# Two graph attention layers on one core: the loops over pairs of graphs written out on three engines

**Profile.** The page is one execution under the profiler, slowest core; times in us unless marked ns, Lnnn a source line. Parts: engine busy times, 40 slices in busy tenths (PEclk is TensorE's granted clock), DMA queues, the critical chain, the costliest instruction groups (busy, mean ns, idle before and its releaser), DMA issues.

```text
span 3203.8 us, 107615 instructions
## 1 busy us (share of the span) xinstructions
PE 3146.7 (98%) x35716; PEld 2778.7 (87%) x35716; DVE 2694.4 (84%) x6152; ACT 2707.9 (85%) x3854; POOL 640.5 (20%) x1480
## 2 busy tenths in 40 slices
PE   8999999999999978999999999999999999999999
PEld 7999999998999967888888888888888888888888
DVE  7877777777777747999999998999998999999998
ACT  7777777777777748999999998999998999999998
POOL 5444444444444210000000000000000000000000
PEclk9999999999999989999999999999999999999999
DMA  7856656565656533232232232132132132132211
GB/s 252 249 184 198 192 184 192 188 197 175 196 183 198 179 102 88 70 86 68 64 83 74 62 87 68 54 94 68 60 95 61 60 93 68 54 88 75 61 54 39
DMA packets 374665, 372.11 MB, mean 116 GB/s; under 512 B 45952, under 2 KB 339584, under 8 KB 358016
## 3 DMA queue, kind: packets, MB, share of 16 engines
q1 hardware_dynamic: 374400, 368.76, 38.7%
HBM read 284.69 MB, written 83.89 MB: 115 GB/s over the span
## 4 chain that ended last, share of the span: by engine, by line
PE 61%; SPq 1%; issue 1%; ACT 0%; DVE 0%; DMA 0%; POOLq 0%; POOL 0%; DVEq 0%
PE l_ring_ L1754 29%; PE l_scores_ L1743 15%; PE l_av_ L1771 15%; PE l_ring_ L1785 1%; PE l_ring_ L1779 0%; SPq L1623 0%; SPq L1616 0%; DMA l_q_<-kept_stacks 0%; ACT l_t_ L1857 0%; DVE l_t_ L1912 0%; SPq L1643 0%; SPq L1654 0%; ACT l_pt_ L1862 0%; SPq L1631 0%; SPq L2039 0%
## 5 line engine op out<-in xcount | busy, mean ns | idle before, releaser
L1912 DVE CUSTOM_DVE_ANT_0 l_t_<-l_scores_,l_mask_ 128x1024 f32<-128x1024 f32 x1024 | 1220.7, 1220 | 126.5 <-PE l_ring_ L1754 48.1
L1754 PE MATMUL l_ring_<-c_ident,l_t_ 128*128 128x128 f32 x8192 | 1107.5, 276 | 8.4 <-issue 6.6
L1754 PEld LDWEIGHTS l_ring_<-c_ident,l_t_ 128*128 128x128 f32 x8192 | 942.1, 141 | 183.3 <-issue 60.4
L1857 ACT ACTIVATE l_t_<-l_t_,l_neg_max_ 128x2048 f32<-128x2048 f32 x512 | 1027.9, 2008 | 70.6 <-DVE l_neg_max_ L1918 55.4
L1862 ACT ACTIVATE l_pt_<-l_ring_ 128x512 f32<-128x512 f32 x1536 | 828.9, 593 | 95.6 <-PE l_ring_ L1754 95.4
L1743 PE MATMUL l_scores_<-l_keys_,l_q_ 96*128 96x512 f32 x2048 | 721.1, 440 | 22.4 <-DMA l_keys_<-kept_stacks 18.1
L450 PE MATMUL l_av_<-l_xv_,l_pt_ 128*128 128x128 f32 x4096 | 520.0, 275 | 0.0
L1771 PE MATMUL l_av_<-l_pt_,l_v_ 128*32 128x128 f32 x16384 | 501.9, 275 | 0.2 <-issue 0.2
L450 PEld LDWEIGHTS l_av_<-l_xv_,l_pt_ 128*128 128x128 f32 x4096 | 487.7, 192 | 0.0
L1771 PEld LDWEIGHTS l_av_<-l_pt_,l_v_ 128*32 128x32 f32 x16384 | 433.0, 110 | 59.4 <-issue 59.1
L549 ACT ACTIVATE l_pt_<-l_blocks_ 128x512 f32<-128x512 f32 x512 | 292.0, 596 | 178.0 <-PE l_blocks_ L436 176.8
(11 more groups left out here) (85 smaller groups left out, 2149.7 us busy)
## 6 DMA issues: line engine op xcount, KB each, us to landing
l_adj_<-adj SPq DMA_DIRECT2D x128, 1024.0 KB, 5.2
l_mask_<-kept_mask SPq DMA_DIRECT2D x128, 512.0 KB, 3.3
kept_stacks<-l_qk_ SPq DMA_DIRECT2D x384, 128.0 KB, 1.9
l_q_<-kept_stacks SPq DMA_DIRECT2D x1536, 16.0 KB, 1.7
l_keys_<-kept_stacks SPq DMA_DIRECT2D x96, 256.0 KB, 4.3
kept_x1v<-l_x1v_ SPq DMA_DIRECT2D x128, 128.0 KB, 1.7
l_xv_<-x SPq DMA_DIRECT2D x32, 256.0 KB, 5.7
kept_mask<-l_mask_ SPq DMA_DIRECT2D x16, 512.0 KB, 6.9
```

The source lines that it names most:

```text
L1754: last = nc.tensor.transpose(bank((h, g))[:, k * P:(k + 1) * P], t[:, h, m * P:(m + 1) * P], c["ident"][:])
L1857: nc.scalar.activation(t[:, h, :], t[:, h, :], ACT.Exp, bias=neg_max[:, h:h + 1], accum_out=row_sum[p][:, h:h + 1]).then_inc(prob_done, 1)
L1912: nc.vector.tensor_tensor_reduce(out=t[:, h, cols], in0=scores[:, cols], in1=mask[p][:, cols], scale=1.0, scalar=-3.0e38, op0=ALU.add, op1 ...
```

**Timings so far.**

- time, median of 3 runs: 3203.85 us (3202.02 to 3204.08)
- profiled execution, its own time: 3205.64 us
- its span in the profile: 3203.8 us
- PE busy: 3146.7 us (98%), 35716 matmuls
- PE weight loads busy: 2778.7 us (87%)
- DVE busy: 2694.4 us (84%)
- ACT busy: 2707.9 us (85%)
- POOL busy: 640.5 us (20%)
- DMA queue q8, kind instruction: 144 packets, 2.36 MB
- DMA queue q14, kind instruction: 121 packets, 0.99 MB
- granted clock of TensorE, mean: 0.99

**Computes.**

```python
def _L0_gnn_ref(h, adj, a_0, a_1, a_2, a_3):
    def scores(a):
        return leaky_relu(jnp.einsum('bnd,bmd->bnm', h * a, h), negative_slope=0.2)
    alpha = jnp.full(adj.shape, NEG_INF)
    for k, a in enumerate((a_0, a_1, a_2, a_3)):
        alpha = jnp.where(adj == k + 1, scores(a), alpha)
    return jnp.einsum('bnm,bmd->bnd', jax.nn.softmax(alpha, axis=-1), h)

def _L1_gnn_ref(x, adj, in_proj_w, in_proj_b, out_w, out_b):
    mask = jnp.where(adj[0] == 0, -1e9, 0.0)
    q, k, v = split(x @ in_proj_w.T + in_proj_b)          # 4 heads of 32
    scores = jnp.einsum('bhnd,bhmd->bhnm', q, k) / sqrt(32) + mask
    out = jnp.einsum('bhnm,bhmd->bhnd', jax.nn.softmax(scores, axis=-1), v)
    return merge_heads(out) @ out_w.T + out_b

x = _layernorm(x + _L0_gnn_ref(x, adj, ...))
x = _layernorm(x + _L1_gnn_ref(x, adj, ...))
```

**Patch.** The outer loop over pairs of graphs is no longer a loop in the engine's program: its body is emitted three times, with the graph's number a constant, on GpSimd, TensorE and VectorE in layer 0 and on TensorE in layer 1. The inner loops of layer 1, the loops of ScalarE and those of SyncE stay.

```diff
@@ layer 0, GpSimd
                 graph(0, 0)
-                with pool.Fori(0, B // 2 - 1) as two:
+                for two in range(B // 2 - 1):
                     graph(two * 2 + 1, 1)
                     graph(two * 2 + 2, 0)
                 graph(B - 1, 1, last=True)
@@ layer 0, TensorE
-                with pe.Fori(0, B // 2 - 1) as two:
+                for two in range(B // 2 - 1):
                     graph(two * 2 + 1, 1)
                     graph(two * 2 + 2, 0)
@@ layer 0, VectorE
-                with dve.Fori(0, B // 2 - 1) as two:
+                for two in range(B // 2 - 1):
                     graph(two * 2 + 1, 1)
                     graph(two * 2 + 2, 0)
```

**Effect.** The kernel now needs 0.52% less time.

| | before | changed |
|---|---|---|
| median time | 3202.35 us (3199.04 to 3204.08, 5 runs) | 3186.24 us (3184.17 to 3187.78, 5 runs) |
| profiled execution, its own time | 3205.64 us | 3184.17 us |
| its span | 3203.8 us | 3182.3 us |
| q8, instruction | 144 packets | 132 packets |
| q14, instruction | 121 packets | 110 packets |

The ratio is 0.9948, 95% interval 0.9937 to 0.9959: 16.1 us faster. Rows of the two traces say where time went; the medians say how much it was.

What follows compares the result with a forecast made beforehand. The prediction took TensorE to bound the kernel wherever the change acts; 14.6 us in layer 1 plus 5.4 us in layer 0 made 20.0 us, from 3203.9 to 3183.9 us; it predicted 3184 us, range 3176 to 3194.

Steps and rivals of the forecast that it cites:

- The strongest way to a slower kernel: Longer programs fetched throughout, one more TensorE stall of about 2 us per graph body: about 3210 us; slower by over 0.2%: 0.03.
- this arithmetic hides under TensorE: In the loops written out, counts computed in registers become constants; this was hidden under TensorE, so no gain was counted.
- they could hold TensorE at the same place: In layer 0, jumps of VectorE and GpSimd could otherwise hold TensorE where its own loop jumps; no separate size given.
- The term that was mis-sized: Layer 1, TensorE's two jumps back: 6.90 + 7.74 = 14.6 us, from the distance between neighbouring graphs across each jump.
- The layer 0 term: Layer 0, TensorE's two jumps back: 4.5 us of idle time plus 0.9 us for the clock, 5.4 us.
- Its part for the clock: Layer 0, stretch with the second jump: mean granted clock 0.96 over 22 us, an estimated 0.9 us beyond idle time.
- each jump costs more than its idle time by a lower clock: At each jump back in both layers, TensorE returns at a lower granted clock, which costs time on top of idle time.

**Why the prediction was right in its cause and a little high in its size.**

**Main cause.** The time fell from 3202.35 to 3186.24 us (16.1 us) because TensorE, which bounds the kernel, no longer jumps back to a loop head far behind it. Each of the four jumps had left it idle for 1.75 to 3.7 us, 11.1 us together, and at three of them it came back at a granted clock of 0.50, for 3.4, 6.8 and 10.2 us in the profiled execution. With TensorE's loop of layer 1 alone put back the kernel took 3194.37 us (8.1 us more; its trace falls behind that of the changed kernel in two steps, of 4.7 and 4.8 us, one at each jump); with its loop of layer 0 alone put back 3191.48 us (5.2 us more, in two steps of 1.9 and 4.4 us).

**A jump costs when code is fetched with it.** The inner loop of layer 1, with a body of two tiles, jumps back without idle time (in the changed kernel TensorE is busy for the whole of the 180 us from 1480 to 1660 us), and no packet of instruction queue q8, which brings TensorE's code, comes while it loops. With bodies of six tiles in that loop, and so fewer jumps, the kernel took 3220.07 us, 4.2 us more for each of eight jumps; with bodies of four tiles 3261.39 us, 4.7 us for each of sixteen, and thirteen q8 packets came in 100 us where the two tile body had none. The idle time of a jump was about 3 us either way, and with each of the 36 jumps of this kind in the traces a q8 packet started, within 1.1 us of the moment when TensorE ran dry. So it is not the jump itself, nor how far it goes: idle time stood where packets came with the jump, and none where they did not. At seven packets of 16 KB for four tiles, four tiles of code are an estimated 115 KB and two an estimated 57 KB. The shorter body looped without a packet and the longer did not; the bound lies between them, and no run places it more closely.

**The written-out loops add no stall.** The strongest way to a slower kernel was that longer programs would stall on their fetches. They did not: the changed kernel's waits of TensorE have no idle time without a releaser above 0.2 us, and it fetched less, 132 and 110 instruction packets where there were 144 and 121. Straight code had run without a stall inside the old loop's body (beside the four jumps, no such wait of TensorE above 0.3 us in the kernel before), and that carried over.

**Counts in registers cost nothing that shows.** The forecast that this arithmetic hides under TensorE holds in layer 0, where a graph takes 143.8 us with counts in registers as with constants. In layer 1 a graph became 0.2 us longer (246.13 to 246.35 us), some 1.2 us over the layer, which the forecast put at nothing. It is not shown to belong to the registers: a graph of layer 1 took about 0.1 us less with TensorE's loop of layer 1 put back, and also about 0.1 us less with only VectorE's and GpSimd's loops of layer 0 put back, where nothing in layer 1 had changed. Its cause stays open.

**VectorE and GpSimd.** That they could hold TensorE at the same place held: with only their loops put back in layer 0 the kernel took 3189.33 us, 3.1 us more, and its trace steps by 1.7 and 1.6 us at the two jumps. At the first VectorE stood for 2.80 us, and TensorE waited 1.54 us for the tile that it made late. This does not add to TensorE's own 5.2 us where all jump at once, since the stalls ran side by side (at the first jump of the kernel before VectorE stood from 454.82 to 457.81 us and TensorE from 455.48 to 457.23 us): layer 0 lost 6.2 us in the trace with TensorE's loop alone and 6.6 and 6.9 us in two traces of the kernel before, which has all three. Writing out TensorE's loops alone would have left these 3.1 us in the kernel.

**The term that was mis-sized.** The forecast gain of 20.0 us, where 16.1 were measured, gave layer 1 14.6 us. That term was read from one trace as the distance between graphs across each jump, and it holds 6.6 us of idle time and 8.0 us of slower work behind it. The idle part is steady: 6.3 us with that loop alone put back. The other part is not: the mean granted clock of 20 us around the two jumps was 0.83 and 0.74 in that execution, 0.83 and 0.91 in another of the same kernel, and 0.91 twice with the loop alone put back, where the two steps made 9.5 us in the trace and 8.1 us between medians. The execution that was profiled was itself 3.3 us slower than its kernel's median.

The layer 0 term, 5.4 us forecast, measured 5.2 us between medians and 6.2 to 6.9 us in traces. Its part for the clock, 0.9 us, was read from a window that ends at 750 us, while the clock stayed low beyond it (0.55 in the mean from 750 to 752 us); the second step of layer 0 (4.6 us) less its idle time (2.7 us) gives 1.9 us. The forecast also said that each jump costs more than its idle time by a lower clock, and at the first jump of layer 0 this failed: the clock did not fall behind 1.75 us of idle time (1.00 in the mean from 440 to 470 us), and the step was 2.0 us.

8.1 + 5.2 = 13.3 of the 16.1 us are shown one by one; the other 2.8 us lie within the spread of single runs (several us in each kernel), and about 1.5 us between the layers was seen in the traces but not isolated. The same distance came at 1.0 to 1.9 us with any one of the loops put back, even that of layer 1, which jumps later, and at 0.2 us or less in the kernels with four and six tiles in a body. Its cause stays open.

**The clock.** Twelve turns took 2.81 us right after 3.04 us of idle time, where the granted clock was 0.50, and 1.48 us in the steady stretch, where it was 1.00. How long TensorE had been idle does not settle it by itself: with bodies of four tiles the clock fell at eleven of sixteen jumps, and it stayed at 1.00 behind one of 3.42 us, while with bodies of six tiles it fell behind one of 2.54 us.

**What to carry to other kernels.**

Look for idle time that waits for nothing, "<-issue", on the engine that bounds the kernel, and see whether it sits where a long loop body starts again; count the instruction packets around it (three on q8 and four on q14 in 10 us at the first jump here, one and none with the loops written out). If so, write the loop out, or keep its body as short as one that loops without such packets; fewer jumps over a longer body can be worse (33.8 us lost here with eight jumps in the layer in place of 47). Size the gain from the idle time, which repeats, and take the slower clock behind it as a range: between nothing and 5 us for a jump here (at most the step of 7.7 us less its 2.9 us of idle time), and not the same in each execution (at that jump a mean granted clock of 0.74 over 20 us in one, 0.91 in another).

**What the runs showed of the hardware that was not expected.**

- A jump of about 3 us costs 4.2 to 4.7 us on a TensorE that is otherwise always busy, since in most cases slower work follows on the idle time, at a granted clock of 0.50 for 3.4 to 10.2 us; VectorE's jump, 2.8 us idle, reached TensorE as a step of 1.7 us and left the granted clock at 1.00.
- A body of four tiles was already too long for TensorE, though two tiles looped with no fetch in 100 us, and the idle time at the jump was about the same for four tiles, six tiles and two graphs (3.2, 2.8 and 3.3 us).
- The clock does not fall behind every such jump: at six of eight with bodies of six tiles, at eleven of sixteen with bodies of four.
- A queue packet of instructions is 16 KB on q8 (2.36 MB in 144) and 8 KB on q14 (0.99 MB in 121).
